# Edge positions read by a maximum over the blocks instead of a product and a sum

## Chip, cores and metric

One core of a Trainium2 chip runs the whole program. The metric is the device time of one execution in microseconds (us), as the median of several runs. The kernel is written by hand in program order for each engine; semaphores join the engines.

## What is computed

A graph layer over 6250 nodes of 256 features and 100000 edges, then a mixture of 8 experts, two per token. What matters here is the graph layer:

```
hi = h[ei]; hj = h[ej]
msg = silu(concat(hi, hj, d2) @ mW1 + mb1)
msg = silu(layer_norm(msg) @ mW2 + mb2)
agg = segment_sum(msg, ei, num_segments=6250)
y = silu(concat(h, agg) @ uW1 + ub1) @ uW2 + ub2
```

To sum messages by source node on TensorE, the kernel first sorts the 100000 edges into 50 blocks of 125 source nodes. For each edge it computes a position (how many edges of the same block stand ahead of it, plus the start of that block), and writes the edge's record to that position.

## The kernel before, in words

The edges lie as 125 partitions by 800 columns. They are treated as 16 groups (`NG`) of 50 columns (`GC`), and each group as 5 steps (`NS`) of 10 columns (`SB`); 80 steps in all. Group `g`, step `s` is step `m = 5g + s`.

Ahead of the sort, VectorE builds for each group a one-hot table of the edges' blocks (`one_hot(g)`, 125 x 50 x 50 in bf16, lines 561 to 567), TensorE counts them, and VectorE computes block starts and chunk homes (lines 584 to 638). This stretch ends at 113 us. ScalarE meanwhile computes the row statistics of `x` (`mean` and `spread`, lines 795 and 801).

Then comes the **sort stage**, 114 to 485 us. In it each engine runs an order written out by hand:

- TensorE, per step: ten fp32 matmuls that sort ten columns (line 967, `sorted_ps`), then on even `m` the transposes of a node tile (`turn`, line 933) and on odd `m` its products (`products`, lines 941, 948, 949), then `position_sums` for the group two ahead (lines 899, 903, 906). `position_sums(g, s)` leaves in PSUM bank `s`, for 10 columns and each of the 50 blocks, the position that an edge would have in that block. Its last matmul uses `trib`, the strictly triangular matrix of ones. It waits for `rank_taken`, since it overwrites the bank that VectorE has read.
- VectorE, per step: `operands` (lines 680, 682, 686) builds the one-hot matrices that the sort matmuls use. Between them stand the read-out of the next group's positions (`take`, line 649, and `add_up`, line 656), the node tiles' rest parts (`second` 693, `third` 697), and once per group `whole` (661), `split_a` (664 to 666) and `split_b` (669, 670), which turn positions into high and low parts. Before the loop stand the five read-outs of group 0.
- ScalarE, per step: `weights` (line 833, ten small activations that multiply a one-hot by the edge weight; it waits for line 680's result). Each odd step ends with `update_half` and `halves` (816, 822, 823), which wait for TensorE's products. After each group it stages 104 columns (`staged`, line 861).
- GpSimd scatters each staged group to HBM with 13 indirect DMAs (line 540), one every third gated by TensorE's progress.

After the sort, node tiles 40 to 49 are finished, the sorted records are read back (line 546) and unpacked on VectorE (from line 763), and the message stage starts at 532 us. It is followed by the update and the experts.

The read-out of a position: the bank holds 50 values per edge, one per block, of which the edge's own is wanted. `take` multiplies the bank by the one-hot table into `prod` (two buffers), and `add_up` sums the 50 products per edge.

Of the kernel before, what the change touches and what calls it, by code (L numbers as in the profile page):

```python
# [19 lines left out]
AX = mybir.AxisListType  # L20

P = 128
N, D, E, X = 6250, 256, 100000, 8
KC = D // P
NB = 125
BK = N // NB
EC = E // NB

CQ = 4
CF = 2 * CQ  # L30
GC = 50
NG = EC // GC
SB = 10
NS = GC // SB
GQ = (GC * NB + BK * (CQ - 1)) // CQ
# [18 lines left out]
WORK = 17616  # L54
EPS = 1e-5
RND = 12582912.0
assert BK * NB == N and EC * NB == E and NG * GC == EC and NS * SB == GC
assert G == 2 * PAIRS == TR * TP and TP <= P and LO <= NB and BX <= NB
PARTS = [slice(0, 80), slice(80, NB)]
# [69 lines left out]
def wait(eng, sem, value):  # L129

    if isinstance(value, int) and value <= 0:
        return
    eng.wait_ge(sem, value)
# [10 lines left out]
def gnn_moe_kernel(nc, x, src, dst, edge_w, mW1, mb1, ln_g, ln_b, mW2, mb2, uW1, ub1, uW2, ub2,  # L144
                   router_w, w1, b1, w2, b2, out):
    ctx = ExitStack()
    with ctx:
        def sb(name, shape, dt=f32):
            return ctx.enter_context(nc.sbuf_tensor(name, shape, dt))

        def sem(name):
            return ctx.enter_context(nc.semaphore(name))
# [24 lines left out]
        ident = sb("ident", [P, P])  # L177
# [5 lines left out]
        ps = ctx.enter_context(nc.psum_tensor("ps", [P, 8, 512], f32))  # L183
# [3 lines left out]
        def cut(floats, shape=None, dt=f32, restart=False, **dims):  # L187

            if restart:
                at[0] = 0  # L190
            a = work[:, at[0]:at[0] + floats]
            at[0] += floats
            assert at[0] <= WORK
            a = a if dt == f32 else a.bitcast(dt)
            return a.rearrange(shape, **dims) if shape else a

        e = slice(0, NB)
# [24 lines left out]
        lov = cut(RI * SB * 2 * LO, "p (r c f n) -> p r c f n", r=RI, c=SB, n=LO)  # L222
        assert at[0] == ring_end
        lo1 = cut(2 * SB * LO // 2, "p (r c n) -> p r c n", dt=bf16, r=2, c=SB)
        prod = cut(2 * GC // NS * BK, "p (r c b) -> p r c b", r=2, c=SB)
        val = cut(EC * 2, "p (c f) -> p c f", f=2)
        onesf = cut(P)
        onesh = cut(P // 2, dt=bf16)
        trib = cut(P // 2, dt=bf16)
# [37 lines left out]
        def one_hot(g):  # L267

            flat = ohb[:, g * GC * BK:(g + 1) * GC * BK] if g < NG - 1 else ohl[:, 0:GC * BK]
            return flat.rearrange("p (c b) -> p c b", c=GC)  # L270

        prods = prod.rearrange("p r c b -> p (r c b)")
        tri = prods[:, 0:P]
        los = lo1.rearrange("p r c n -> p (r c n)").bitcast(f32)
        part = lo1.rearrange("p r c n -> p (r c n)")[:, 0:D]
# [30 lines left out]
        tri_ready = sem("tri_ready")  # L306
# [8 lines left out]
        home_ready = sem("chunk_homes")  # L315
        rank_ps = sem("positions_summed")
        rank_taken = sem("positions_taken")
        pos_ready = sem("positions_added_up")
        lo_ready = sem("low_one_hots")
        lov_ready = sem("sort_operands")  # L320
        w_ready = sem("sort_weights")
# [66 lines left out]
        with nc.Block() as block:  # L388
# [163 lines left out]
            def _(dve):  # L552
                done = [0]

                def link(ins):

                    done[0] += 1
                    ins.then_inc(rk, 1)
                    dve.wait_ge(rk, done[0])

                v = nc.vector
# [9 lines left out]
                link(v.tensor_scalar(blkf[e], srcf[e], -float(NB // 2), 1.0 / NB, ALU.add, ALU.mult))  # L571
                link(v.tensor_scalar(blkf[e], blkf[e], RND, None, ALU.add))
                link(v.tensor_scalar(blkf[e], blkf[e], RND, None, ALU.subtract))
                dve.wait_ge(consts, 14)
# [2 lines left out]
                dve.wait_ge(zeros_out, 80)  # L577
                block_one_hots(NG - 1)
                v.tensor_copy(ahead[0:NC, :], tri[0:NC, 0:NC]).then_inc(tri_ready, 1)
                v.tensor_copy(trib, tri).then_inc(tri_ready, 1)  # L580
                for p in (32, 64):
                    v.memset(ahead[p:p + 1, :], float(CQ)).then_inc(tri_ready, 1)
                dve.wait_ge(edges_in, 32)
# [1 line left out]
                                            op0=ALU.mult, op1=ALU.add))  # L585
# [17 lines left out]
                o = slice(0, 65)  # L603
                link(v.tensor_scalar(step_of[o], lc[o], 32.0 * RND, None, ALU.add))
                link(v.tensor_scalar(step_of[o], step_of[o], 32.0 * RND, None, ALU.subtract))
                dve.wait_ge(tt_ready, 2)
# [26 lines left out]
                for k in range(KQ):  # L633
                    link(v.scalar_tensor_tensor(out=sel[k % 2], in0=lcp, scalar=float(P * k), in1=step_of,
                                                op0=ALU.is_le, op1=ALU.mult))
# [4 lines left out]
                qi, hii, ti, loi = small  # L640
                pos, hif, lof = spot
                made = [0]

                def take(g, s):

                    m = g * NS + s
                    dve.wait_ge(rank_ps, m + 1)
                    wait(dve, pos_ready, m - 1)
                    v.tensor_tensor(prod[e, s % 2], one_hot(g)[e, s * SB:(s + 1) * SB, :],
                                    ps[e, s, 0:SB * BK].rearrange("p (c b) -> p c b", c=SB),  # L650
                                    ALU.mult).then_inc(rank_taken, 1)

                def add_up(g, s):

                    dve.wait_ge(rank_taken, g * NS + s + 1)
                    v.tensor_reduce(out=pos[e, s * SB:(s + 1) * SB], in_=prod[e, s % 2], axis=AX.X, op=ALU.add).then_inc(pos_ready, 1)

                def whole(g):

                    dve.wait_ge(pos_ready, (g + 1) * NS)  # L660
                    link(v.tensor_copy(qi[e], pos[e]))

                def split_a():
                    link(v.tensor_scalar(hii[e], qi[e], 2, P - 1, ALU.arith_shift_right, ALU.bitwise_and))
# [3 lines left out]
                def split_b():  # L668
                    link(v.tensor_copy(hif[e], hii[e]))
                    link(v.tensor_tensor(lof[e], loi[e], ti[e], ALU.add))  # L670

                def operands(g, s):

                    m = g * NS + s
                    r = m % RI
                    wait(dve, sorted_ps, m - RI + 1)
                    wait(dve, lov_ready, m - 1)
                    wait(dve, w_ready, m - 1)
                    cols = slice(s * SB, (s + 1) * SB)
                    v.tensor_tensor(lo1[e, m % 2], lof[e, cols].unsqueeze(2).to_broadcast([NB, SB, LO]),  # L680
                                    iota_f[e, 0:LO].unsqueeze(1).to_broadcast([NB, SB, LO]), ALU.is_equal).then_inc(lo_ready, 1)
                    v.tensor_tensor(hi1[e, r], hif[e, cols].unsqueeze(2).to_broadcast([NB, SB, P]),
                                    iota_f[e, :].unsqueeze(1).to_broadcast([NB, SB, P]), ALU.is_equal).then_inc(rk, 1)
                    done[0] += 1
                    dve.wait_ge(lo_ready, m + 1)
                    v.tensor_tensor(lov[e, r, :, 0, :], lo1[e, m % 2],
                                    val[e, g * GC + s * SB:g * GC + (s + 1) * SB, 0:1].to_broadcast([NB, SB, LO]),
                                    ALU.mult).then_inc(lov_ready, 1)
# [10 lines left out]
                def node_parts(m):  # L699

                    if m % 2 == 1 and m >= 3:
                        second((m - 3) // 2)
                    if m % 2 == 0 and m >= 4:
                        third((m - 4) // 2)
# [5 lines left out]
                v.tensor_scalar(mv1[e, :, 1], mv1[e, :, 1], EPS, None, ALU.add).then_inc(var_ready, 1)  # L710
                for s in range(NS):
                    take(0, s)
                    if s > 0:
                        add_up(0, s - 1)
                add_up(0, NS - 1)
                whole(0)
                dve.wait_ge(std_ready, 1)
                link(v.reciprocal(mv1[e, :, 1], mv1[e, :, 1]))
# [3 lines left out]
                for g in range(NG):  # L722
                    more = g + 1 < NG
                    for s in range(NS):
                        operands(g, s)
                        if more and s < NS - 2:
                            if s > 0:
                                add_up(g + 1, s - 1)
                            take(g + 1, s)
                        node_parts(g * NS + s)  # L730
                        if more and s == NS - 3:
                            take(g + 1, NS - 2)
                        if more and s == NS - 2:
                            add_up(g + 1, NS - 3)
                            take(g + 1, NS - 1)
                            add_up(g + 1, NS - 2)
                            add_up(g + 1, NS - 1)
                            whole(g + 1)
                            split_a()
                        if more and s == NS - 1:  # L740
                            dve.wait_ge(lov_ready, (g + 1) * NS)
                            split_b()
# [10 lines left out]
                for k in range(KC):  # L753
                    v.scalar_tensor_tensor(out=W2c[:, k], in0=ps[:, 0, 0:D], scalar=-1.0 / D, in1=W2g[:, k],
                                           op0=ALU.mult, op1=ALU.add)
# [31 lines left out]
            def _(act):  # L787
# [30 lines left out]

                def halves(t):
                    act.wait_ge(ab_ready, t + 1)  # L820
                    act.wait_ge(rank_taken, NS * (min((3 * D * (t + 1) - 1) // (GC * BK), NG - 2) + 1))
                    nc.scalar.activation(ablk[e, t, 0], ps[e, ab_bank(t), 0:D], ACT.Copy).then_inc(b_copied, 1)
                    nc.scalar.activation(agg[e, t, :], ps[e, ab_bank(t), D:2 * D], ACT.Copy).then_inc(b_copied, 1)

# [29 lines left out]
                for m in range(NG * NS):  # L854
                    if m + 1 < NG * NS:
                        weights(m + 1)
                    if m % NS == NS - 1:
                        g = m // NS
# [4 lines left out]
                    t = m // 2  # L863
# [1239 lines left out]
```

## Time and profile before

| | |
|---|---|
| median of 3 runs | 2620.54 us (2618.84 to 2621.6) |
| profiled execution: span | 2619.9 us |
| profiled execution: time outside its span | none is given; the span stands for its own time |
| sort stage, first position read-out to last products | 114.0 to 485.1 us |
| TensorE matmul busy | 2388.6 us (91%) |
| VectorE busy | 2018.6 us (77%) |
| ScalarE busy | 1717.4 us (66%) |
| GpSimd busy | 1355.2 us (52%) |

The profile's page shows one execution. Busy times are of the whole span, so the share of an engine says little about one stage: the sort stage is 14% of the span. Matmul ends are modelled; the starts of instructions are what is measured. In the rows below, "x20" in a timeline row means twenty merged records of one line (an fp32 matmul leaves two records), and a bracket holds the engine's idle time ahead of the row and what ended it.

### The profile page before, as it was taken

The page shows a single profiled execution, that of the slowest core. Times are in us where ns is not written, and L with a number is a line of the kernel's source. Part 1 is how long each engine was busy: PE and PEld are TensorE (multiplying, and loading weights), DVE is VectorE, ACT ScalarE, POOL GpSimd, SP SyncE. Part 2 cuts the span into 40 slices and gives each one's busy share as a digit, 9 for nine tenths or more (in the row PEclk, how much of TensorE's full clock was granted, in tenths as well). Part 3 has the DMA queues.
Part 4 walks back from the last instruction along what each step waited for, and adds up shares of the span by engine and source line. Part 5 has one row for each costly group of instructions (what it writes and reads, how often), then busy time and mean ns, then how long its engine had stood idle before and what let it go on. Part 6 is the DMA issues. An engine that isn't in the chain of part 4 may idle for free. (4 is left out here: it accounts for less than half of the span.)

```text
span 2619.9 us, 61469 instructions
## 1 busy us (share of the span) xinstructions
PE 2388.6 (91%) x15228; PEld 2049.5 (78%) x15229; DVE 2018.6 (77%) x6331; ACT 1717.4 (66%) x5993; POOL 1355.2 (52%) x1343
## 2 busy tenths in 40 slices
PE   4299999879999999999999999999999989729997
PEld 4187888658888888888888888888888878618886
DVE  8899999477777777777777777777777767856553
ACT  1777777667777777777777777777777746623432
POOL 2057777555555555555555555555555311467566
PEclk8599999989999999999999999999999999759998
DMA  7111111243333333333333333333345653346775
GB/s 156 46 28 33 30 34 33 71 116 103 99 107 98 107 101 102 102 101 106 99 107 98 107 100 101 103 100 104 101 124 115 80 179 87 129 175 201 211 123 65
DMA packets 154006, 267.36 MB, mean 102 GB/s; under 512 B 35152, under 2 KB 103342, under 8 KB 151779
## 3 DMA queue, kind: packets, MB, share of 16 engines
q0 software_dynamic: 64656, 147.39, 21.3%
q1 hardware_dynamic: 89245, 118.71, 16.9%
q8 instruction: 49, 0.80, 0.1%
q14 instruction: 56, 0.46, 0.1%
HBM read 215.87 MB, written 75.13 MB: 111 GB/s over the span
## 5 line engine op out<-in xcount | busy, mean ns | idle before, releaser
L1092 POOL DMA_INDIRECT work<-dst_half,stage_i x848 | 810.7, 956 | 760.9 <-PE ps L1300 582.9
L1283 PE MATMUL ps<-W2c,work 128*128 128x256 f32 x3392 | 802.3, 379 | 0.0
L1283 PEld LDWEIGHTS ps<-W2c,work 128*128 128x128 f32 x3392 | 612.0, 190 | 70.7
L1118 DVE TENSOR_TENSOR agg<-agg,ps 125x256 f32 x848 | 353.7, 417 | 254.6 <-PE ps L1300 246.9
L1224 ACT ACTIVATE work<-ps 128x512 f32<-128x512 f32 x424 | 251.9, 594 | 351.5 <-PE ps L1300 351.4
L1300 PE MATMUL ps<-work 128*125 128x256 f32 x1696 | 435.2, 379 | 1.3 <-ACT work L1245 1.3
L1239 ACT ACTIVATE work<-work 128x256 f32<-128x256 f32 x848 | 341.2, 404 | 54.1 <-DVE work L1145 50.5
L1197 DVE SCALAR_TENSOR_TENSOR work<-ps,work,b2c 128x256 f32<-128x256 f32 x848 | 368.2, 475 | 0.0
L1274 PE MATMUL ps<-ablk,work 128*128 x2544 | 351.2, 275 | 16.1 <-DVE work L1166 9.8
L540 POOL DMA_INDIRECT edge_records<-stage,work x208 | 260.9, 1254 | 178.5 <-PE ps L967 113.8
L1231 ACT ACTIVATE work<-work 128x256 f32<-128x256 f32 x848 | 340.7, 406 | 0.3
L1274 PEld LDWEIGHTS ps<-ablk,work 128*128 128x128 bf16 x2544 | 250.3, 98 | 100.3 <-issue 19.0
L1300 PEld LDWEIGHTS ps<-work 128*125 128x125 f32 x1696 | 285.4, 188 | 25.8 <-ACT work L1245 1.7
L1189 DVE TENSOR_TENSOR work<-ps,work 128x512 f32<-128x512 f32 x424 | 289.5, 683 | 0.6 <-DMA work<-dst_half,stage_i 0.6
L1245 ACT ACTIVATE work<-work 128x512 f32<-128x512 f32 x424 | 265.0, 625 | 10.7 <-DVE work L1197 10.7
L1293 PE MATMUL ps<-ident,work 128*128 128x128 f32 x1696 | 255.4, 273 | 0.0
L1293 PEld LDWEIGHTS ps<-ident,work 128*128 128x128 f32 x1696 | 212.6, 141 | 42.6
L833 ACT ACTIVATE work<-work 125x52 f32<-125x52 bf16 x800 | 191.1, 327 | 43.7 <-DVE work L680 37.4
L967 PEld LDWEIGHTS ps<-work 125*128 125x128 f32 x1600 | 191.0, 195 | 33.5 <-issue 15.1
L967 PE MATMUL ps<-work 125*128 125x104 f32 x1600 | 195.4, 278 | 21.2 <-ACT work L833 19.3
L1927 POOL DMA_INDIRECT out<-work x112 | 141.6, 1264 | 65.3 <-DVE work L1994 22.1
L1208 DVE TENSOR_TENSOR work<-iota_f,rec 128x250 f32<-128x250 f32 x424 | 174.0, 410 | 0.0
(297 smaller groups left out, 3403.2 us busy)
## 6 DMA issues: line engine op xcount, KB each, us to landing
work<-tile_sources SPq DMA_DIRECT2D x106, 250.0 KB
work<-dst_half,stage_i POOLq DMA_INDIRECT x848, 2.8
first_choice_tokens<-pad_rows SPq DMA_DIRECT2D x100, 128.5 KB
work<-first_choice_tokens SPq DMA_DIRECT2D x28, 258.0 KB, 3.6
work<-second_choice_tokens SPq DMA_DIRECT2D x28, 258.0 KB, 3.1
work<-first_choice_tokens SPq DMA_DIRECT2D x28, 256.0 KB
second_choice_tokens<-pad_rows SPq DMA_DIRECT2D x100, 64.5 KB
update_node_half<-work SPq DMA_DIRECT2D x25, 250.0 KB, 2.3
```

The source lines that it names most:

```text
L967: last = t_.matmul(ps[:, 5, 0:2 * LO], hi1[e, r, c, :], lov[e, r, c].rearrange("p f n -> p (f n)"), start=(s + c == 0), stop=(s * SB + c = ...
L1092: pool.indirect_dma_start(bg[:, r, u, :], None, dstd, bass.IndirectOffsetOnAxis(ap=stage_i[:, c:c + 1], axis=0)).then_inc(gath[r], 16)
L1118: v.tensor_tensor(d, d, ps[0:NB, (7, 0)[a.mod(2)], u * D:(u + 1) * D], ALU.add).then_inc(agg_add, 1)
L1189: v.tensor_tensor(bg[:, r].rearrange("p u n -> p (u n)"), ps[:, 1 + s, :], bg[:, r].rearrange("p u n -> p (u n)"), ALU.add).then_inc(pre_s ...
L1197: last = v.scalar_tensor_tensor(out=zb[:, u], in0=ps[:, 5 + s, u * D:(u + 1) * D], scalar=rstd[:, z.mod(RQ), u:u + 1], in1=b2c[:, :], op0= ...
L1231: last = nc.scalar.activation(junk[:, u], sa[:, a.mod(RS), u], ACT.Square, accum_out=ssq[:, a.mod(RQ), u:u + 1])
L1239: last = nc.scalar.activation(sa[:, a.mod(RS), u], bg[:, a.mod(RB), u], ACT.Silu, accum_out=ssum[:, a.mod(RQ), u:u + 1])
L1245: nc.scalar.activation(msg[:, a.mod(2)], zb[:, :, :], ACT.Silu).then_inc(msg_ready, 1)
L1274: last = t_.matmul(ps[:, 1 + s, u * D:(u + 1) * D], ohT[:, m.mod(8) // TB, c:c + P], ablkf[:, bass.ds(o + k * D, D)], start=(k == 0), stop ...
L1283: last = t_.matmul(ps[:, 5 + s, u * D:(u + 1) * D], sT[:, a.mod(RT), u, k], W2c[:, k], start=(k == 0), stop=(k == KC - 1))
L1293: last = t_.transpose(ps[:, 3 + s, c:c + P], sa[:, a.mod(RS), u, k * P:(k + 1) * P], ident[:, :])
L1300: last = t_.matmul(ps[0:NB, (7, 0)[a.mod(2)], u * D:(u + 1) * D], eh[:, a.mod(RE), u], msg[:, a.mod(2), u], start=True, stop=True)
```

## The change

`take` becomes one reduction straight from PSUM, a maximum over the 50 blocks. So that the own block's value is the greatest, the triangular matrix gets 8192 on its diagonal: the edge's own one-hot then adds 8192 on its own block and on no other. All positions are below 8192. `whole`, which converted the positions to integers, now subtracts 8192 as well. `add_up`, the product buffer's use, and the semaphore between them go. ScalarE's `halves` waits for `rank_ps` (TensorE's position sums) where it waited for `rank_taken`, since VectorE no longer reads the one-hot table that it overwrites.

```diff
+OWN = 8192.0
+assert CQ * (GQ + 1) <= OWN
-                v.tensor_copy(trib, tri).then_inc(tri_ready, 1)
+                v.scalar_tensor_tensor(out=trib, in0=ident[:, :], scalar=OWN, in1=tri, op0=ALU.mult, op1=ALU.add).then_inc(tri_ready, 1)
                 def take(g, s):
-                    m = g * NS + s
-                    dve.wait_ge(rank_ps, m + 1)
-                    wait(dve, pos_ready, m - 1)
-                    v.tensor_tensor(prod[e, s % 2], one_hot(g)[e, s * SB:(s + 1) * SB, :],
-                                    ps[e, s, 0:SB * BK].rearrange("p (c b) -> p c b", c=SB),
-                                    ALU.mult).then_inc(rank_taken, 1)
-                def add_up(g, s):
-                    dve.wait_ge(rank_taken, g * NS + s + 1)
-                    v.tensor_reduce(out=pos[e, s * SB:(s + 1) * SB], in_=prod[e, s % 2], axis=AX.X, op=ALU.add).then_inc(pos_ready, 1)
+                    dve.wait_ge(rank_ps, g * NS + s + 1)
+                    v.tensor_reduce(out=pos[e, s * SB:(s + 1) * SB], in_=ps[e, s, 0:SB * BK].rearrange("p (c b) -> p c b", c=SB),
+                                    axis=AX.X, op=ALU.max).then_inc(rank_taken, 1)
                 def whole(g):
-                    dve.wait_ge(pos_ready, (g + 1) * NS)
-                    link(v.tensor_copy(qi[e], pos[e]))
+                    dve.wait_ge(rank_taken, (g + 1) * NS)
+                    link(v.tensor_scalar(qi[e], pos[e], -OWN, None, ALU.add))
...
                     for s in range(NS):
                         operands(g, s)
                         if more and s < NS - 2:
-                            if s > 0:
-                                add_up(g + 1, s - 1)
                             take(g + 1, s)
                         node_parts(g * NS + s)
                         if more and s == NS - 3:
                             take(g + 1, NS - 2)
                         if more and s == NS - 2:
-                            add_up(g + 1, NS - 3)
                             take(g + 1, NS - 1)
-                            add_up(g + 1, NS - 2)
-                            add_up(g + 1, NS - 1)
                             whole(g + 1)
                             split_a()
...
                 def halves(t):
                     act.wait_ge(ab_ready, t + 1)
-                    act.wait_ge(rank_taken, NS * (min((3 * D * (t + 1) - 1) // (GC * BK), NG - 2) + 1))
+                    act.wait_ge(rank_ps, NS * (min((3 * D * (t + 1) - 1) // (GC * BK), NG - 2) + 1))
```

The order on VectorE at the start of the sort stage, before (the names are the program's buffers: `ps` is PSUM, `ablk` holds the one-hot tables, `work` is scratch that holds nearly all else):

```order
77 L649 TENSOR_TENSOR work<-ablk,ps 125x500 x2
78 L656 TENSOR_REDUCE work<-work 125x10
79 L649 TENSOR_TENSOR work<-ablk,ps 125x500
80 L656 TENSOR_REDUCE work<-work 125x10
81 L649 TENSOR_TENSOR work<-ablk,ps 125x500
82 L656 TENSOR_REDUCE work<-work 125x10
83 L649 TENSOR_TENSOR work<-ablk,ps 125x500
84 L656 TENSOR_REDUCE work<-work 125x10 x2
85 L661 CAST work<-work 125x50
```

and at the same place as one piece of the difference, on VectorE as well:

```order
+L647 TENSOR_REDUCE work<-ps 125x10 x5
+L653 TENSOR_SCALAR work<-work 125x50
+L707 RECIPROCAL mv<-mv 125x50
+L708 TENSOR_TENSOR work<-work,mv 125x50
+L656 TENSOR_SCALAR work<-work 125x50
```

Ten instructions became five; nothing else stands between the row statistics and the first `whole`. The same in the loop, VectorE in the second half of a group, before (`[waits ...]` names the semaphores that an instruction waits for):

```order
208 L686 TENSOR_TENSOR work<-work 125x10x52 [waits low_one_hots]
209 L656 TENSOR_REDUCE work<-work 125x10 [waits positions_taken]
210 L649 TENSOR_TENSOR work<-ablk,ps 125x500 [waits positions_added_up,positions_summed]
211 L693 TENSOR_TENSOR work<-ps,ablk 125x256 [waits third_part,ab_copied]
212 L649 TENSOR_TENSOR work<-ablk,ps 125x500 [waits positions_added_up,positions_summed]
213 L680 TENSOR_TENSOR work<-work,iota_f 125x520 [waits sort_weights,sort_operands,columns_sorted]
214 L682 TENSOR_TENSOR work<-work,iota_f 125x1280
215 L686 TENSOR_TENSOR work<-work 125x10x52 [waits low_one_hots]
216 L697 TENSOR_TENSOR ablk<-work,ablk 125x256 [waits second_part]
217 L656 TENSOR_REDUCE work<-work 125x10 [waits positions_taken]
218 L649 TENSOR_TENSOR work<-ablk,ps 125x500 [waits positions_added_up,positions_summed]
219 L656 TENSOR_REDUCE work<-work 125x10 [waits positions_taken] x2
```

and of the change (`operands` is now at lines 672, 674, 678, `second` at 685, `third` at 689, `take` at 647):

```order
188 L678 TENSOR_TENSOR work<-work 125x10x52 [waits low_one_hots]
189 L647 TENSOR_REDUCE work<-ps 125x10 [waits positions_summed]
190 L685 TENSOR_TENSOR work<-ps,ablk 125x256 [waits third_part,ab_copied]
191 L647 TENSOR_REDUCE work<-ps 125x10 [waits positions_summed]
192 L672 TENSOR_TENSOR work<-work,iota_f 125x520 [waits sort_weights,sort_operands,columns_sorted]
193 L674 TENSOR_TENSOR work<-work,iota_f 125x1280
194 L678 TENSOR_TENSOR work<-work 125x10x52 [waits low_one_hots]
195 L689 TENSOR_TENSOR ablk<-work,ablk 125x256 [waits second_part]
196 L647 TENSOR_REDUCE work<-ps 125x10 [waits positions_summed]
```

Each read-out stands where its product stood; the sums are gone. TensorE, ScalarE, GpSimd and the DMA queue have the same instructions in the same order as before.

## Rows read from the trace of the kernel before

**Rows 1.** The page, busy tenths in 40 slices of 65.5 us: TensorE, VectorE.
```profile
PE   4299999879999999999999999999999989729997
...
DVE  8899999477777777777777777777777767856553
```

**Rows 2.** Busy time by stretch: six stretches of 150 to 450 us summed, then a short one.
```profile
sum 300.00, PE 287.36 PEld 243.51 DVE 294.04 ACT 224.20 POOL 219.94; mean PE 47.89 PEld 40.59 DVE 49.01 ACT 37.37 POOL 36.66
...
165.00:170.00 5.00, 3.86 (x22) 3.89 (x23) 4.93 (x10) 4.08 (x18) 4.09 (x4) 0.70 0.03 4
```

**Rows 3.** Groups by line and shape, VectorE, 150 to 450 us: busy, mean ns | idle before.
```profile
L680 DVE TENSOR_TENSOR work<-work,iota_f 125x520 bf16<-125x520 f32 x66 | 45.8, 694 | 0.9
L656 DVE TENSOR_REDUCE work<-work 125x10 f32<-125x500 f32 x67 | 43.4, 664 | 0.0
L649 DVE TENSOR_TENSOR work<-ablk,ps 125x500 f32<-125x500 bf16 x64 | 42.7, 667 | 1.4
...
L693 DVE TENSOR_TENSOR work<-ps,ablk 125x256 f32<-125x256 f32 x33 | 13.8, 417 | 1.5 <-ACT agg L823 1.4
```

**Rows 4.** Line 661 (`whole`, once per group): durations, first and last start.
```profile
L661 DVE CAST work<-work x16: 189/190/191, 120.5 to 455.6; 125x50 int32<-125x50 f32 x16
```

**Rows 5.** Timeline of VectorE, the first and last read-out rows of group 0.
```profile
113.97 1.25 DVE L649 TENSOR_TENSOR work<-ablk,ps 125x500 f32<-125x500 bf16 x2
...
119.22 1.25 DVE L656 TENSOR_REDUCE work<-work 125x10 f32<-125x500 f32 x2
```

**Rows 6.** Timeline of TensorE, 134 to 173 us: start us, us; products end at line 949.
```profile
134.87 0.27 PE L949 MATMUL ps<-work 65*125 65x256 bf16 x1
...
143.34 0.27 PE L949 MATMUL ps<-work 65*125 65x256 bf16 x1
...
152.35 0.27 PE L949 MATMUL ps<-work 65*125 65x256 bf16 x1
...
160.66 0.27 PE L949 MATMUL ps<-work 65*125 65x256 bf16 x1
...
166.14 3.78 PE L967 MATMUL ps<-work 125*128 125x104 f32 x20 [1.70 <-ACT work L833]
...
172.69 0.27 PE L949 MATMUL ps<-work 65*125 65x256 bf16 x1
```

**Rows 7.** Timeline, 476 to 486 us, TensorE and ScalarE, after the last read-outs.
```profile
476.77 0.27 PE L949 MATMUL ps<-work 65*125 65x256 bf16 x1
...
477.08 0.38 ACT L822 ACTIVATE ablk<-ps 125x256 bf16<-125x256 f32 x1 [1.45 <-PE ps L949]
...
480.15 2.45 PE L967 MATMUL ps<-work 125*128 125x104 f32 x20 [0.68 <-ACT work L833]
...
485.07 0.27 PE L949 MATMUL ps<-work 65*125 65x256 bf16 x1
```

**Rows 8.** Groups by line, VectorE, 60 to 112 us: PSUM source, then SBUF source.
```profile
L593 DVE TENSOR_SCALAR work<-ps 128x800 int32<-128x800 f32 x1 | 1.0, 991 | 0.0
...
L636 DVE TENSOR_REDUCE work<-work 128x16 f32<-128x816 f32 x13 | 13.1, 1004 | 0.5
```

**Rows 9.** Waits: VectorE ahead of 114 us (us in total, times, longest).
```profile
DVE mv L708 <- ACT ps L801: 3.9, 1, 3.9
```

**Rows 10.** GpSimd's scatters, 150 to 450 us, and two of its waits for TensorE.
```profile
L540 POOL DMA_INDIRECT edge_records<-stage,work x171 | 220.3, 1288 | 165.8 <-PE ps L967 113.5 <-issue 49.1 <-PE ps L949 3.2
...
446.81 2.05 POOL L540 DMA_INDIRECT edge_records<-stage,work  x1 [4.70 <-PE ps L967]
...
490.11 0.96 POOL L540 DMA_INDIRECT edge_records<-stage,work  x1 [0.88 <-PE ps L949]
```

**Rows 11.** Reading back the records (landing), and the first instruction that uses them.
```profile
L546 POOL DMA_DIRECT2D work<-edge_records x2: 548/572/595, 505.6 to 506.2; - x2
...
DMA to landing us min/median/max: 5.7/5.8/5.8
...
517.75 0.68 DVE L763 CAST work<-work 106x1024 int32<-106x1024 f32 x1
```

More of the change, by code:

```diff
@@ L224, in gnn_moe_kernel @@
         lo1 = cut(2 * SB * LO // 2, "p (r c n) -> p r c n", dt=bf16, r=2, c=SB)
-        prod = cut(2 * GC // NS * BK, "p (r c b) -> p r c b", r=2, c=SB)
+        prods = cut(2 * GC // NS * BK)
         val = cut(EC * 2, "p (c f) -> p c f", f=2)
@@ L270, in one_hot @@
             return flat.rearrange("p (c b) -> p c b", c=GC)
-        prods = prod.rearrange("p r c b -> p (r c b)")
         tri = prods[:, 0:P]
@@ L317, in gnn_moe_kernel @@
         rank_taken = sem("positions_taken")
-        pos_ready = sem("positions_added_up")
         lo_ready = sem("low_one_hots")
@@ L712, in _ @@
                     take(0, s)
-                    if s > 0:
-                        add_up(0, s - 1)
-                add_up(0, NS - 1)
                 whole(0)
@@ L726, in _ @@
                         if more and s < NS - 2:
-                            if s > 0:
-                                add_up(g + 1, s - 1)
                             take(g + 1, s)
```

## The prediction

> **What bounds the kernel now.** I read the page first for where VectorE matters at all. In slices 3 to 7 (131 to 458 us) VectorE and TensorE both stand at nine tenths; in slice 8 VectorE falls to four, and behind that it is mostly at seven beside a TensorE at nine [rows 1]. So the change can act only in the sort stage, and there two engines are full. The stretches say it closer: of 300 us VectorE is busy 294.0 and TensorE 287.4, GpSimd 219.9, ScalarE 224.2 [rows 2]. VectorE is the bound: `whole`, once per group, starts 16 times from 120.5 to 455.6 us [rows 4], 335.1 / 15 = **22.34 us per group**, and VectorE has almost no idle time in it.
>
> The question is what stands right behind it. I take TensorE's own pace from stretches where it does not wait, measured from one line 949 (the end of a node tile's products, every second step) to the next [rows 6]. From 134.87 to 143.34 is 8.47 us, with two calls of `position_sums` in between; 143.34 to 152.35 is 9.01 us, with three; so one call is 0.54 us. 152.35 to 160.66 is 8.31, with one call, although 7.93 would be left by that count. That is another loop, which the end of the stage shows bare, with no call at all [rows 7]: products done at 476.77, ScalarE's `halves` at 477.08, then ten `weights`, then TensorE's sort at 480.15 after 0.68 us of waiting for them, products again at 485.07, 8.30 us in all. It is a loop between TensorE and ScalarE, free of VectorE.
>
> 160.66 to 172.69 took 12.03 us for two calls, where 8.47 would do: here TensorE waited 1.70 us for `weights`, which had waited for VectorE's late one-hot, and the twenty sort records behind it took 3.78 us [rows 6] at a granted clock of 0.70 between 165 and 170 us [rows 2]. Such a wait comes once in two groups.
>
> **The change, part by part.**
>
> *Read-outs in the loop.* 75 products of 667 ns and 75 sums of 664 ns [rows 3] become 75 maxima. On VectorE two instructions overlap a little: two products in a row take 1.25 us [rows 5], so one costs 0.587 us of pace. The maximum over 125 x 500 from PSUM is not in the trace. The reduction out of SBUF takes 664 ns for 500 elements and 1004 for 816 [rows 3, 8], 1.08 ns an element; an instruction out of PSUM takes 991 ns for 800 [rows 8], and 300 elements less by that slope are 667. So neither the operation nor the source shows an extra. I take 667, which is also the row that reads the same bank and the same 500 elements [rows 3]; the ends are 0.66 and, if source and operation together broke the rate to half (500 x 1.08 ns more), 1.2 us. VectorE then needs 22.34 - 5 x 0.587 = **19.4 us per group**.
>
> The Trainium skill prices the source differently: "VectorE: DVE Perf Modes", section on the TRN2 errata, has a fixed 120 cycles for a VectorE instruction out of PSUM against 58 out of SBUF. An estimate from that page puts the maximum 65 ns above the sum it replaces, and the kernel's time 0.3 us above mine, all of it in the five read-outs before the loop. The rows don't bear this out: at 800 elements the PSUM row is not above the SBUF row.
>
> *What the loop becomes.* 19.4 is below TensorE's need, so TensorE and its loop with ScalarE set the pace. In two groups (five intervals from products to products) the calls fall 2, 3, 1, 2, 2: 8.47 + 9.01 + 8.30 + 8.47 + 8.47 = 42.7 us, 21.36 per group. Groups 0 to 13 make `position_sums` calls, hence 7 x 42.7 = 299.0 us for 35 intervals; the last four intervals have none, 4 x 8.30 = 33.2. Sum 332.2 us from the first line 949 (134.87) to the last (485.07), where now stand 350.2: **18.0 us less**. VectorE removes 5 x 0.587 = 2.9 us a group, and about 1.0 of it reaches the time; the rest becomes VectorE waiting in `second`, for ScalarE's `halves`.
>
> Does VectorE keep ahead at the end of a group, where `whole` and the splits come in a lump? After `halves` it can run from about 1.2 us behind a line 949. It then has `second` (0.42 [rows 3]), in the worst case one read-out (0.59), `whole` and the three of `split_a` (four of 0.19 and up [rows 4], about 1.1 with the gaps between them), and the first one-hot (0.69 [rows 3]): ready at 4.0 us. ScalarE wants it at 4.3, after `halves` and ten `weights` (with which it fills the 3.1 us from 477.08 to 480.15 [rows 7]), a copy and its own `second`, and TensorE wants the outcome only after 8.5. So it holds, by 0.3 us to ScalarE and by over 2 us to TensorE, once per two groups. These are differences of starts within the pattern above, and the tightest point of the forecast.
>
> *Read-outs before the loop.* Ten instructions from 113.97 to 120.47 [rows 5], 6.50 us, with waits for each other, become five of 0.587 and an end of 0.08: 3.0 us. Nothing else holds `whole` there: the bank sums of group 0 are long done, and the next operands, one-hots and the first sort all hang on VectorE. **3.5 us less**, all of it on the path. TensorE makes the five position sums of group 1 in this stretch, each behind a read-out, but is free before the first sort asks for it. The bounds are 3.2 us with 0.06 more per maximum, and 5.3 if TensorE's shorter pause brings its clock up sooner: a step's sort records take 2.45 us at full clock [rows 7] and 3.78 where it was 0.70 on average [rows 6], so a first sort wholly at the lower level is an estimated 4.3.
>
> *At no cost:* `whole` as subtraction instead of conversion (both one pass over 50 columns, 190 ns [rows 4]). `trib` as a two-input instruction of 128 columns instead of a copy: at most 0.2 us more, ahead of a point where VectorE waits 3.9 us for ScalarE's row statistics [rows 9]; without that cover it would cost those 0.2. ScalarE's `halves` on `rank_ps` instead of `rank_taken`: never the last wait, as the bank sums are a group ahead.
>
> *Does it last to the end?* GpSimd's 13 scatters per group take 13 x (1.288 + 0.30 issue) = 20.6 us [rows 10] against 21.36: it fits by 0.7. Its last group waits for TensorE's products of tile 40 in any case (0.88 us, at 490.11 [rows 10]). The records' read-back is issued by 506.2 and lands 5.8 us later, 512.0; the first use is at 517.75 and had no wait [rows 11], so 5.7 us of lag are covered. Past 532 us the program starts afresh from that chain, TensorE-bound, and is shifted whole.
>
> **Sum.** 18.0 + 3.5 = 21.5 us. The profiled execution spans 2619.9 us and the median is 2620.5, so they are as good as the same: 2620.5 - 21.5 = **2599.0 us**.
>
> **The rivals.**
>
> *VectorE keeps the pace and the whole cut is gained.* 75 x 0.587 = 44 plus 3.5 gives 2573. The Trainium skill, "Trainium Kernel Development and Optimization", section Performance Expectations, says matmul busy time tells little of how near its limit TensorE is, and that the busy share of its weight loads does. By that share, 243.5 of 300 us or 81% [rows 2], TensorE would have 19% to spare, which is this rival. Against it: the intervals of 8.47, 9.01 and 8.30 us repeat where VectorE was ahead [rows 6, 7], and the last of them has nothing of VectorE in it. Chance 0.04.
>
> *GpSimd becomes the bound.* If its scatters take 22.3 us a group (1.42 + 0.30 each) instead of 20.6, it lags 0.9 more in each of 15 groups, 14 us, of which 5.7 are covered: 2607. For it: it has only 0.7 to spare. Against: it now waits up to 4.70 us for TensorE once in two groups [rows 10], and its durations were taken beside a VectorE that worked without pause. With a smaller part of it, or VectorE late at the group's lump (one wait of 1 us in two groups), 2602 to 2610. Chance 0.12.
>
> *No gain.* The maximum from PSUM takes 1.15 to 1.25 us (the upper end above), VectorE stays at 21.8 to 22.3 a group: 2613 to 2621. Chance 0.04.
>
> *Slower.* The same mechanism past its turning point: a maximum of over 1.25 us costs more than the product and the sum did. At a third of the rate, 667 + 2 x 540 = 1.75 us, VectorE needs 22.34 - 10 x 0.587 + 5 x 1.67 = 24.8 us a group; 15 x 2.5, and 1.9 ahead of the loop: 2660. The place is `take`, and nothing in rows 8 points there. Chance 0.02.
>
> That the change doesn't do what it says is hardly possible: five read-outs stand in the new order where ten instructions stood.
>
> **How the numbers follow.** 0.78 for the forecast case, 2595 to 2604: 2 us lower for the clock at the start, 2 for a stall I count as inherent, and above for small waits of VectorE. To hold 8 in 10 with the next likely case I reach over most of the GpSimd rival: 2594.5 to 2606.5. A measurement tells 0.2% or 5.2 us from no change; below 2615.3 is faster: 0.78 + 0.04 + 0.12 and a piece of "no gain", 0.94; within, 0.04; slower, 0.02.
>
> **What would show it.** Right: the maxima at 0.66 to 0.68 us; `whole` of group 0 near 117.0 and then every 21.4 us; no wait of TensorE for `weights` above 1 us and no granted clock below 1.00 from 135 us on; VectorE idle some 2 us a group before `second`; last line 949 near 463.6; first use of the records near 496. Wrong: a maximum above 0.8 us; waits for `weights` still there in every second group (the lump argument fails); VectorE idle for the records ahead of their first use (GpSimd).

## The result and the profile after

The changed kernel takes 2599.23 us (median of 4 runs, 2596.34 to 2600.34) against 2620.28 of the kernel before in the same comparison: ratio 0.9916, 95% interval 0.9905 to 0.9928, or 21 us less. The profiled execution spans 2598.5 us against 2619.9, 21.4 less.

The page, busy tenths of TensorE and VectorE, which answer to [rows 1]:

```profile
PE   4299999789999999999999999999999988729997
...
DVE  8889898377777777777777777777777767856553
```

VectorE has left the nine in three of the five slices of [rows 1] that show nine for both, TensorE in none. Groups by line and shape, VectorE, 135 to 430 us, with mean ns and idle time before (answering to [rows 3]; line 647 is `take`, 685 `second`, 653 `whole`):

```profile
L647 DVE TENSOR_REDUCE work<-ps 125x10 f32<-125x500 f32 x70 | 46.9, 670 | 0.0
...
L685 DVE TENSOR_TENSOR work<-ps,ablk 125x256 f32<-125x256 f32 x34 | 14.4, 423 | 23.9 <-ACT agg L807 23.9
L653 DVE TENSOR_SCALAR work<-work 125x50 int32<-125x50 f32 x14 | 3.9, 280 | 0.5
```

The maximum costs 670 ns, and VectorE now stands idle ahead of `second` for 23.9 us in 14 groups, 1.7 a group. TensorE, in the same stretch, has no row at all in the view of waits (which does not list a pause as short as one that is shown further down). Its timeline at the place of [rows 6] (line 933 is the old 949, the end of a tile's products):

```profile
159.08 0.27 PE L933 MATMUL ps<-work 65*125 65x256 bf16 x1
167.55 0.27 PE L933 MATMUL ps<-work 65*125 65x256 bf16 x1
```

The interval that took 12.03 us takes 8.47. The first and last such rows of the loop stand at 133.30 and 465.62, 332.32 us apart for the 350.20 of before:

```profile
133.30 0.27 PE L933 MATMUL ps<-work 65*125 65x256 bf16 x1
...
465.62 0.27 PE L933 MATMUL ps<-work 65*125 65x256 bf16 x1
```

The timeline at the start of the stage, all engines, answering to [rows 5]:

```profile
114.74 0.19 DVE L700 TENSOR_SCALAR mv<-work 125x50 f32<-125x50 f32 x1 [3.92 <-ACT ps L785]
...
115.29 3.01 DVE L647 TENSOR_REDUCE work<-ps 125x10 f32<-125x500 f32 x5
...
118.34 0.19 DVE L653 TENSOR_SCALAR work<-work 125x50 int32<-125x50 f32 x1
...
123.60 4.56 PE L951 MATMUL ps<-work 125*128 125x104 f32 x20 [2.18 <-ACT work L817]
```

Five maxima in a row take 3.01 us where ten instructions took 6.50. But the row ahead of them stands at 114.74: this execution reached the sort stage 1.3 us later than the profiled one of before, in a part that the change does not touch but for one instruction under a wait of 3.92 us. And the first sort took 4.56 us for 4.21: its granted clock was 0.50, the lower level, throughout (123.60 to 128.16 us), and 0.56 on average in the kernel before (125.76 to 129.97).

So the 21.4 us between the two profiled executions are, by segment:

| segment | before | after | difference |
|---|---|---|---|
| to the last row statistic (line 710, now 702) | 113.86 | 115.19 | +1.33 |
| from there to `whole` of group 0 | 6.64 | 3.15 | -3.49 |
| from there to the end of the first products | 14.37 | 14.96 | +0.59 |
| loop, first to last products | 350.20 | 332.32 | -17.88 |
| from there to the message stage (first read of `rec`, at 534.92 and 513.65) | 49.85 | 48.03 | -1.82 |
| message stage to the end | 2085.0 | 2084.8 | -0.1 |

The fifth row needs a look, since nothing of the change is in it. TensorE waits 2.12 us there in both executions, and in the stretch behind that wait (20 to 25 us behind the last products) its granted clock was 0.67 on average before and 1.00 after. In the eleven other profiled executions this segment took 47.9 to 50.4 us, and 48.6 in one of the kernel before with more work for TensorE, so a short one needs no maximum. But all four executions with a loop of 332.3 us lie at 47.9 to 48.2; whether the change has a part in the 1.8 us is not shown. The first and third row vary as well, 113.0 to 115.4 and 14.2 to 15.7 in the eleven others, with either kind of read-out.

### The profile page after: what moved, and what is told of

It reads as the page before. It is cut to its first block and busy times, and to the rows that moved or that the text cites. A ratio compares the mean times of both kernels' runs of the same rounds, so it can differ in the third digit from the quotient of the medians.

```text
span 2598.5 us, 61311 instructions
## 1 busy us (share of the span) xinstructions
PE 2378.3 (92%) x15228; PEld 2044.2 (79%) x15229; DVE 1975.0 (76%) x6251; ACT 1718.3 (66%) x5993; POOL 1357.2 (52%) x1343
## 3 DMA queue, kind: packets, MB, share of 16 engines
q0 software_dynamic: 64656, 147.39, 21.4%
## 5 line engine op out<-in xcount | busy, mean ns | idle before, releaser
L1277 PEld LDWEIGHTS ps<-ident,work 128*128 128x128 f32 x1696 | 212.6, 141 | 42.6
L951 PEld LDWEIGHTS ps<-work 125*128 125x128 f32 x1600 | 190.8, 194 | 14.9 <-issue 11.9
```

The source lines that it names most:

```text
L951: last = t_.matmul(ps[:, 5, 0:2 * LO], hi1[e, r, c, :], lov[e, r, c].rearrange("p f n -> p (f n)"), start=(s + c == 0), stop=(s * SB + c = ...
L1277: last = t_.transpose(ps[:, 3 + s, c:c + P], sa[:, a.mod(RS), u, k * P:(k + 1) * P], ident[:, :])
```

## The experiments

The theory: in the loop of the sort stage VectorE gave up 2.9 us a group, and only the first 1.0 counts, because TensorE's own work (8.47 us for two steps with two bank sums) and a loop between TensorE and ScalarE (8.30) stand behind it. The main rival: VectorE is the bound in both kernels. All loop times below are from the first to the last products in the one profiled execution; the ratios are to the kernel before, timed on the same chip.

**Before the loop alone.** The read-outs take a maximum where a rule says so, else product and sum, which the matrix with 8192 allows too:

```diff
+def by_max(g, s): return g == 0
 def take(g, s):
+    if by_max(g, s): v.tensor_reduce(out=pos[...], in_=bank, op=ALU.max).then_inc(rank_taken, 1)
+    else:            v.tensor_tensor(prod[...], one_hot(g)[...], bank, ALU.mult).then_inc(rank_taken, 1)
 def whole(g):
+    wait(dve, rank_taken, (g + 1) * NS)
+    wait(dve, pos_ready, sum(q <= g for q, _ in sums))
+    link(v.tensor_scalar(qi[e], pos[e], -OWN, None, ALU.add))
```

(`sums` lists the read-outs that are still product and sum.) So in this and the next three kernels `whole` waits for two semaphores, where the kernel before and the changed kernel have one.

> Only the five read-outs of group 0, ahead of the loop, are a maximum; the 75 in the loop stay product and sum. The maxima save 5 x 0.587 and the waits between product and sum, and everything behind hangs on VectorE there: 3.5 us less than before (2616.8), whole of group 0 some 3.1 us behind the first read-out. Rival, the bank sums of group 1 or the row statistics hold the first sort anyway: within 1 us of before.

2619.53 us, ratio 0.9992 (0.9983 to 1.0001), about 2 us less and short of the 3.5 expected; the interval holds both that and zero. In the profile the read-outs do give 3.5 us (3.15 from the last row statistic to `whole`, for 6.64). But from `whole` of group 0 to the last products this kernel took 366.3 us, for 364.6 of the kernel before. `whole` in the loop has a part in that, and these rows show it (line 675; 669 is `add_up`):

```profile
203.17 1.25 DVE L669 TENSOR_REDUCE work<-work 125x10 f32<-125x500 f32 x2
204.53 0.19 DVE L675 TENSOR_SCALAR work<-work 125x50 int32<-125x50 f32 x1
```

It starts 0.11 us behind the sums ahead of it, where the single wait of the kernel before leaves 0.03, and five of the fifteen in the loop took 0.38 to 0.39 us instead of 0.19. By an estimate from these that is 15 x 0.07 + 5 x 0.19, or 2.0 us, on the engine that sets the pace here, near the 1.7 by which this stretch is longer. What follows: the 3.5 us are shown at their place; this run does not measure them in the time, since its edit costs VectorE some 2 us in the loop. Against the kernels that differ from the changed one by them and have the same loop (the next one and that with two steps, 2603.1 and 2602.1) the changed kernel's two medians, 2599.2 and 2600.3, are 1.8 to 3.9 us lower, with intervals of the ratios that overlap.

**In the loop alone.**

```diff
-def by_max(g, s): return g == 0
+def by_max(g, s): return g > 0
```

> Product and sum for group 0, a maximum for the 75 read-outs in the loop. If TensorE and its loop with ScalarE set the pace from there: 332 us from the first to the last products instead of 350, 18 us less (2602.5). Rival, VectorE sets the pace in both: 75 x 0.587 = 44 us less (2576).

2603.13 us, ratio 0.9931 (0.9917 to 0.9945); the loop takes 332.33 us, to 0.01 that of the changed kernel. The rival's 2576 is out.

**One step of five, two steps of five.** These ask where the floor lies.

```diff
-def by_max(g, s): return g > 0
+def by_max(g, s): return g > 0 and s == 0
```

> In the loop, only step 0 of each group is read by a maximum (15 read-outs of 75). VectorE is left at 22.34 - 0.59 = 21.75 us a group, above TensorE's 21.36: both theories say 8.8 us less (2611.7), half of what all five steps give by mine, a fifth by the rival (VectorE sets the pace throughout).

2613.31 us, ratio 0.9964 (0.9951 to 0.9978). The loop takes 341.39 us, 8.81 less. That it is 8.8 to 0.01 us is in part luck: no stretch of lower clock (below) fell in this execution's loop, and the double wait of `whole` costs about 1 us here too; from `whole` of group 0 to the last products it is 8.1 less.

```diff
-def by_max(g, s): return g > 0 and s == 0
+def by_max(g, s): return g > 0 and s in (0, 2)
```

> In the loop, steps 0 and 2 are read by a maximum (30 of 75). VectorE is left at 21.17 us a group, just under TensorE's 21.36. If TensorE is the floor: 15 to 18 us less (2602.5 to 2605.5), nearly all that five steps give. Rival, VectorE sets the pace throughout: 17.6 less, but two fifths of what five steps give.

2602.09 us, ratio 0.9925 (0.9912 to 0.9939). The loop takes 332.33 us, the same as with all five. These are the first and last products, in the kernel with two steps:

```profile
135.02 0.27 PE L963 MATMUL ps<-work 65*125 65x256 bf16 x1
...
467.35 0.27 PE L963 MATMUL ps<-work 65*125 65x256 bf16 x1
```

With 15, 30 and 75 maxima the loop loses 8.8, 17.9 and 17.9 us. That is the floor, and it is reached by two fifths of the change. The 17.9 of the 30 alone would fit either theory (17.6 by the rival); what tells them apart is that 45 more give nothing.

**More work for TensorE.** The transposes of node tiles 1 to 34 are done three times, with the same result; once in the changed kernel, once in the kernel before.

```diff
-for k in range(KC):
+for k in list(range(KC)) * (3 if 0 < t < 35 else 1):
     last = t_.transpose(ps[:, u_bank(t), k * NB:(k + 1) * NB], agg[e, t, k * P:(k + 1) * P], ident[e, e])
```

> The changed kernel with the two transposes of node tiles 1 to 34 done three times each (same result), 0.43 us of TensorE more in each of 34 intervals. If TensorE sets the pace: 27 intervals x 0.43 and 7 of the ScalarE kind x 0.06, 12 us more than the changed kernel (2611). Rival, VectorE still sets the pace: no more than 1 us.

2614.36 us, ratio 0.997 (0.996 to 0.998); the loop 344.20 us, 11.9 more than 332.3. 27 intervals are longer by 0.42 or 0.43 us, so there all the added work is paid for; the seven with one bank sum grew from 8.30 to 8.35 only, as expected, since there TensorE had 0.37 to spare. The timed difference to the changed kernel is 14 to 15 us, of which most of the rest lies in a segment that varies in any case (50.1 us from the last products to the message stage, for 48.0).

> The same tripled transposes in the kernel before. If VectorE sets the pace there, TensorE's wait of some 2 us in two groups takes them up: 0 to 2 us more than before (2620.5 to 2622.5), and the waits for the weights shrink or go. Rival, TensorE sets the pace already: 12 us more.

2618.12 us, ratio 0.9991 (0.9982 to 1.0000). The work is taken up, as expected, but the sign was not: the kernel is not slower, and in the profile the loop is 3.9 us shorter (346.34 for 350.20) although TensorE does more. The six stretches from 150 to 450 us of that kernel, summed, show TensorE without gaps; its granted clock was 1.00 in each:

```profile
sum 300.00, PE 299.83 PEld 259.09 DVE 295.54 ACT 227.46 POOL 222.58; mean PE 49.97 PEld 43.18 DVE 49.26 ACT 37.91 POOL 37.10
```

In the kernel before, two of the seven waits (the intervals of 12.03 and 12.23 us, the other five 9.97 to 10.60) were followed by a stretch at a lower clock, at 0.97 over 50 us. In the kernel with the tripled transposes there is no such stretch, and no interval above 9.44 us. This answers to [rows 2]. What the two stretches cost where VectorE sets the pace can be read from `whole` in the kernel before:

```profile
161.76 0.19 DVE L661 CAST work<-work 125x50 int32<-125x50 f32 x1
...
185.14 0.19 DVE L661 CAST work<-work 125x50 int32<-125x50 f32 x1
```

From one to the next are 23.38 us with the stretch in between, and 22.39 from there to the next; the other such interval is 23.49, the remaining ones 22.30 to 22.61, 22.44 on average (the first of all, where the stage begins, 18.96). So the two stretches cost 2.0 us, by an estimate from one execution. Of the 3.9 us another 1.3 is a matter of where the loop is measured from: the first products stood 15.7 us behind `whole` of group 0, for 14.4. From that `whole` to the last products it is 362.05 us for 364.57, 2.5 less, and the medians lie 3.0 apart.

**The bank sums spread evenly.** If TensorE is the floor, and ScalarE's loop is a second one just below it, then the pattern 2, 3, 1, 2, 2 of bank sums wastes 0.37 us in every second group.

```diff
                         if g + 2 < NG and s > 0:
                             position_sums(g + 2, s - 1)
-                    if g + 2 < NG:
-                        position_sums(g + 2, NS - 1)
+                        if 0 < g and g + 1 < NG and s == 0:
+                            position_sums(g + 1, NS - 1)
```

> The changed kernel with the bank sums spread evenly: the call for a group's last step moves from the end of one group to step 0 of the next, so every interval from products to products has two calls, 8.47 us, instead of 2, 3, 1, 2, 2 (8.47, 9.01, 8.30, 8.47, 8.47). If an interval with one call is held at 8.30 by the loop of TensorE and ScalarE: 7 x 0.37 = 2.6 us less than the changed kernel (2596.6). Rival, there is no such second loop, only the sum of TensorE's work: no change.

2596.84 us, ratio 0.9910 (0.9895 to 0.9925). The loop takes 329.61 us, 2.7 less, and the 35 intervals are all 8.46 or 8.47 as here:

```profile
147.69 0.27 PE L933 MATMUL ps<-work 65*125 65x256 bf16 x1
156.16 0.27 PE L933 MATMUL ps<-work 65*125 65x256 bf16 x1
```

That it is ScalarE which holds an interval with one bank sum is seen in the changed kernel, from products at 150.78 to products at 159.08 (line 817 is `weights`, 951 the sort):

```profile
151.63 2.38 ACT L817 ACTIVATE work<-work 125x52 f32<-125x52 bf16 x10
...
153.65 0.37 PE L890 MATMUL ps<-ablk,work 125*128 125x500 bf16 x1
...
154.16 2.45 PE L951 MATMUL ps<-work 125*128 125x104 f32 x20
```

In the intervals with two or three bank sums the sort starts 0.21 us behind the last matmul of a bank sum (line 890). Here it is 0.51, since the ten weights that it needs end at 154.01 only.

> The same spreading in the kernel before. VectorE sets the pace there: within 1 us of before. Rival, TensorE's uneven load is what makes it wait once in two groups: 2 to 4 us less.

2622.38 us, ratio 1.0005 (0.9996 to 1.0014), the loop 349.73: the same edit is worth nothing while VectorE sets the pace.

The changed kernel and the evenly spread one side by side, on another chip:

> The changed kernel itself, beside its variants on one chip: 21 us less than before (2599), loop 332.3 us.

2600.28 us, ratio 0.9925 (0.9912 to 0.9939); loop 332.32.

> The changed kernel with the bank sums spread evenly, once more, beside the changed kernel: 2.7 us less than it, loop 329.6 us, all 35 intervals 8.47. Rival, the first comparison was chance in the times: within 1 us of the changed kernel.

2596.45 us, ratio 0.9906 (0.9891 to 0.9921); loop 329.63. The two intervals of the ratios overlap, so the times alone do not tell the variants apart; the loops do, 2.7 us in both pairs, and both medians lie below. By its loop and its medians the evenly spread kernel is the fastest version tried.

**VectorE's load put back.** Each maximum of the loop is done twice, the first into scratch.

```diff
 dve.wait_ge(rank_ps, g * NS + s + 1)
+if g > 0:
+    v.tensor_reduce(out=prods[e, ...], in_=ps[e, s, 0:SB * BK].rearrange("p (c b) -> p c b", c=SB), axis=AX.X, op=ALU.max)
 v.tensor_reduce(out=pos[...], ...).then_inc(rank_taken, 1)
```

> The changed kernel with every maximum of the loop done twice, the first into scratch that nothing reads: VectorE has 5 x 0.587 us a group more and stands at 22.3 us again, as with product and sum. Loop 346 to 351 us, 14 to 18 us more than the changed kernel (2613 to 2617). If a maximum out of PSUM cost less to VectorE's pace than the product did, it would be less than that.

2613.86 us, ratio 0.9974 (0.9965 to 0.9983), in the range; the loop takes 344.29 us, 1.7 below its range. Groups by line, 150 to 450 us:

```profile
L648 DVE TENSOR_REDUCE work<-ps 125x10 f32<-125x500 f32 x68 | 45.6, 671 | 0.0
```

The second maximum of each pair takes 668 ns. A maximum costs what a product costs, and the loss comes back, though not the whole of it: the loop stays 5.9 us below the 350.2 of the kernel before. No interval exceeds 10.40 us, and the lower clock is missing here, which was worth 2.0 us in the kernel before. Another 1.3 is again the place that the loop is measured from (first products 15.6 us behind `whole` of group 0, for 14.4). The other 2.6 come from VectorE: behind the first interval `whole` follows every 22.26 us on average, for 22.44 in the kernel before without its two stretches. So a product and its sum cost VectorE's pace slightly more, some 0.2 us in a group, than two maxima; which of their waits does it was not tried.

## Why the prediction came out as it did

*The bound behind the bound.* The step that mattered was to cost 75 removed instructions at 18.0 us and not at 44. It held: 17.88 us in the profile, the same with a maximum in two of five steps, and 11.9 us charged for added TensorE work. The 35 intervals foretold (8.47, 9.01, 8.30, 8.47, 8.47) came out to 0.01 us; of the last four, three took 8.30 and one 8.39. The second floor at 8.30 us is shown by the even spreading and by the rows beside it. `whole` follows every 21.36 us behind its first interval, as foretold, and 21.07 with it (118.34 to 434.37).

*The rule on busy shares.* The Trainium skill, "Trainium Kernel Development and Optimization", Performance Expectations, would have judged TensorE by its weight loads, busy 81% before. After the change, in stretches of 50 us from 150 to 400 us, its loads are busy 42.6 to 42.8, 85%. Here the trace does not agree that this share measures the room left: TensorE waits for no engine that the view of waits lists, and what the even spreading still found is 2.7 us in 332.

*The price of the maximum.* 667 ns taken, 670 measured, out of PSUM; the sum out of SBUF took 664 [rows 3]. An estimate from the Trainium skill's fixed costs ("VectorE: DVE Perf Modes", the TRN2 errata) would have it 65 ns above; 6 were measured.

*The price of `whole`.* It was put at nothing more than before, 190 ns. From the fourth group on it took about 400 in every second group and 190 in the others, 280 on average in the row above. The sum does not feel it, since VectorE has time to spare in the loop. Why a conversion with a subtraction takes either time is open: in the kernel with every maximum twice all sixteen took 190.

*The lump at a group's end.* The one-hot was to be ready 4.0 us behind the products and ScalarE to want it at 4.3, so that 0.3 us were left. These are the rows at the tightest place, behind products at 176.02:

```profile
178.06 0.40 DVE L653 TENSOR_SCALAR work<-work 125x50 int32<-125x50 f32 x1
...
179.17 0.70 DVE L672 TENSOR_TENSOR work<-work,iota_f 125x520 bf16<-125x520 f32 x1
...
179.96 2.39 ACT L817 ACTIVATE work<-work 125x52 f32<-125x52 bf16 x10
```

The one-hot ends at 179.87, 3.85 us behind the products, and ScalarE starts on it at 3.94, where it stands at 3.86 in other intervals of this length. So that margin did not hold: ScalarE wanted the one-hot at 3.86 and not at 4.3, and it came 0.08 us late there once in two groups (0.37 in one of them). With 0.19 us for `whole` instead of 0.40 it would have been in time. The other margin, of over 2 us to TensorE, held, and with it the interval of 8.47; that is why nothing of this reaches the time.

*The read-outs before the loop.* 3.5 us foretold, 3.49 between the two profiles at their place. In the time they are less sure: the run meant to show them costs some 2 us elsewhere, and the medians of kernels with the same loop differ by 1.8 to 3.9 us. The bound of 5.3, for a clock that comes up sooner, did not come true: the first sort took longer than before, and wholly at the lower level it took 4.56 us, not the estimated 4.3.

*GpSimd.* It fits, as foretold, and by little. Its mean scatter stayed near its length (1293 ns for 1288), and its row in the view of waits (the first wait, 83.6 us, is that for the stage to begin) leaves 10.3 us of waiting for TensorE's sort in 135 to 430 us:

```profile
POOL edge_records L540 <- PE ps L951: 93.9, 8, 83.6
```

The records landed at 492.7 (issued by 486.8, 5.9 us) ahead of their first use at 496.67.

*What was off.* The places: the last products were put near 463.6 and stood at 465.62, since the stage began 1.3 us later and the way to the first products took 0.6 us more, 0.35 of it in the first sort; the segment behind the last products was 1.8 us shorter. Neither was foretold, and they cancel. So the agreement of the profile's 21.4 us with 21.5 is in part luck, of some 2 us; the loop and the read-outs, 21.4 together, are what the steps got right. And the two stretches of lower clock were counted as time to be won with the waits, which they were, but I had not said that they fall to chance: the kernel before without them would be some 2 us faster, and the change worth that much less. The 22.34 us per group that I took for VectorE's pace is a mean that hides both: it holds the short first interval of 18.96 us and the two long ones, and 22.44 is the ordinary one. The sum does not rest on it.

## What to carry to other kernels

Ahead of cutting work on the busiest engine, measure the period of the loop where that engine was not the last to be waited for, in the trace as it stands; the difference of the periods times their count is what can be gained, however much is cut. Once the next engine sets the pace, look at how evenly its own work falls on the periods: an edit that is worth nothing before can be worth some microseconds after. And compare segments, not spans: two of the six segments here moved by more than 1 us with no cause in the change that a run shows. And an edit that is to isolate one part can cost something at another: one more wait ahead of an instruction was 0.07 us here, on the engine that sets the pace and once a group.

## What the runs showed of the hardware that was not expected

More work for TensorE made the kernel before no slower (ratio 0.9991, 0.9982 to 1.0000) and its loop shorter (346.34 for 350.20 us with 0.43 us more in each of 34 intervals): TensorE's granted clock stayed at 1.00, where waits of 1.3 to 1.9 us were sometimes followed by a stretch with a mean of 0.70 over 5 us, between the levels of 1.2 and 2.4 GHz. Of seven such waits in the profiled execution of the kernel before two had it, of seven in the kernel with the maximum ahead of the loop alone two again (intervals of 12.21 and 11.95 us), and two intervals of the kernel before with its bank sums spread evenly (11.96 and 12.04). But of six waits of 1.2 to 1.7 us in the kernel with every maximum twice none had it. So that the added work kept the clock up is likely and not shown: it may have been chance. A wait of 2.12 us behind the sort stage had such a stretch close behind it in some executions and not in others.

An instruction of 125 x 50 elements on VectorE that subtracts and converts to integers took 0.19 us in some groups and 0.38 to 0.41 in others of the same kernel, and 0.19 in all groups of one kernel; the plain conversion in the kernel before took 0.19 each time. The cause is open.
